# Another order of the same items on all five engines of a fused ViT block

## The edit

All five lists are permuted; every item of the old lists stands in the new ones, and HEAD_ORDER, the buffers and the instructions are untouched. The start of the lists, and a stretch from the middle and the end of TensorE's:

```diff
 PE_WORK = """
-warm_up2:0.0 tok:0.0 tok:0.1 turn_rel:0.0 x1t:0.0 tok:1.0 warm_up3:0.0 v1:0.0 qk1:0.0 v1:0.1 v1:0.2 v1:0.3
-qk1:0.1 score:a0.0 qk1:0.2 qk1:0.3 score:a0.1 qk1:0.4 score:a0.2 qk1:0.5 score:a0.3 turn_p:a0.0 score:a0.4
+warm_up2:0.0 turn_rel:0.0 tok:0.0 tok:0.1 x1t:0.0 warm_up3:0.0 tok:1.0 v1:0.0 qk1:0.0 qk1:0.1 score:a0.0 v1:0.1
+v1:0.2 qk1:0.2 score:a0.1 v1:0.3 qk1:0.3 score:a0.2 qk1:0.4 score:a0.3 turn_p:a0.0 score:a0.4 qk1:0.5 tok:1.1
...
-turn_p:f2.10 score:a5.5 score:a5.6 ft:3.0 score:a5.7 turn_p:f2.11 mix:a5.1 tok:7.0 turn_p:a5.3 ft:3.1
-turn_p:a5.4 mix:a5.2 mix:f2.10 score:f3.0 turn_p:a5.5 turn_p:a5.6 mix:a5.3 proj:3.0 ft:3.2 turn_p:a5.7 mix:a5.4
+score:a5.6 turn_p:f2.11 mix:a5.1 ft:3.0 turn_p:a5.3 score:a5.7 tok:7.0 ft:3.1 mix:a5.2 turn_p:a5.4 ft:3.2
+turn_p:a5.5 mix:f2.10 score:f3.0 mix:a5.3 mix:a5.4 proj:3.0 x1t:6.0 score:f3.2 turn_p:a5.6 mix:a5.5 turn_p:a5.7
...
-score:f7.10 turn_p:f7.8 mix:f7.6 turn_p:f7.9 proj:10.0 turn_p:f7.10 turn_p:f7.11 mix:f7.8 mix:f7.10
+turn_p:f7.5 ft:7.5 score:f7.8 turn_p:f7.6 proj:10.0 turn_p:f7.7 score:f7.10 turn_p:f7.8 mix:f7.4 mix:f7.6
+turn_p:f7.9 turn_p:f7.10 turn_p:f7.11 mix:f7.8 mix:f7.10 project_first:0.0 proj:11.0 proj:12.0
```

The first items of the other lists, before and after (cut to what is named; the lists go on):

```diff
 DVE_WORK
-positions:0.0 new_h:0.0 sum_distances:0.0 new_h:0.1 sum_distances:0.1 extend_distances:0.0 normalise1:0.0
+sum_distances:0.0 sum_distances:0.1 extend_distances:0.0 positions:0.0 new_h:0.0 new_h:0.1 w1_low:0.0
 ACT_WORK
-w1_high:0.0 split_hi1:0.0 w1_high:0.1 w1_high:0.2 qk_copy:0.0 v_copy:0.0 v_copy:0.1 qk_copy:0.1 qk_copy:0.2
+w1_high:0.0 w1_high:0.1 w1_high:0.2 split_hi1:0.0 qk_copy:0.0 qk_copy:0.1 v_copy:0.0 qk_copy:0.2 v_copy:0.1
 POOL_WORK
-rsqrt1:0.0 centre:0.0 scale:a0.0 scale:a0.1 scale:a0.2 scale:a0.3 centre:0.1 scale:a0.4 scale:a0.5
+rsqrt1:0.0 scale:a0.0 scale:a0.1 scale:a0.2 centre:0.0 scale:a0.3 scale:a0.4 centre:0.1 rsqrt1:1.0
 SP_WORK
-first_tok:0.0 load_x:0.0 first_pos:0.0 first_rel:0.0 first_wv:0.0 load_x:1.0 first_wq:0.0 first_wk:0.0
+load_x:0.0 first_rel:0.0 first_tok:0.0 first_pos:0.0 first_wv:0.0 first_wq:0.0 first_wk:0.0 load_x:1.0
```

More of the change, by code:

```diff
@@ new lines @@
+turn_p:a0.1 score:a0.5 turn_p:a0.2 mix:a0.0 mix:a0.1 score:a0.6 score:a0.7 turn_p:a0.3 turn_p:a0.4 mix:a0.2
+tok:2.0 x1t:1.0 mix:a0.3 mix:a0.4 turn_p:a0.5 tok:2.1 turn_p:a0.6 turn_p:a0.7 mix:a0.5 mix:a0.6 mix:a0.7 v1:1.0
+qk1:1.0 out:0.0 v1:1.1 qk1:1.1 score:a1.0 qk1:1.2 score:a1.1 qk1:1.3 score:a1.2 score:a1.3 v1:1.2 v1:1.3
+score:a1.4 turn_p:a1.0 qk1:1.4 qk1:1.5 turn_p:a1.1 turn_p:a1.2 score:a1.5 x2t:0.0 mix:a1.0 turn_p:a1.3
+score:a1.6 mix:a1.1 score:a1.7 qk2:0.0 qk2:0.1 turn_p:a1.4 mix:a1.2 turn_p:a1.5 v2:0.0 mix:a1.3 turn_p:a1.6
@@ new lines @@
+qk2:0.2 turn_p:a1.7 mix:a1.4 x1t:2.0 mix:a1.5 mix:a1.6 mix:a1.7 v1:2.0 v2:0.1 qk1:2.0 out:1.0 qk1:2.1 out:2.0
+tok:3.0 x2t:1.0 score:a2.0 qk1:2.2 qk2:1.0 score:a2.1 qk2:1.1 qk2:1.2 v1:2.1 score:a2.2 score:a2.3 v1:2.2 v2:1.0
+turn_p:a2.0 v2:1.1 tok:3.1 qk1:2.3 turn_p:a2.1 turn_p:a2.2 qk1:2.4 qk1:2.5 score:a2.4 score:a2.5 v1:2.3
+score:a2.6 score:a2.7 x2t:2.0 turn_p:a2.3 mix:a2.0 ft:0.0 mix:a2.1 qk2:2.0 v2:2.0 mix:a2.2 score:f0.0 ft:0.1
+ft:0.2 turn_p:a2.4 turn_p:a2.5 mix:a2.3 qk2:2.1 qk2:2.2 mix:a2.4 ft:0.3 turn_p:a2.6 score:f0.2 x1t:3.0
@@ new lines @@
+turn_p:a2.7 mix:a2.5 mix:a2.6 v2:2.1 mix:a2.7 turn_p:f0.0 turn_p:f0.1 score:f0.4 ft:0.4 out:3.0 v1:3.0 tok:4.0
+turn_p:f0.2 score:f0.6 mix:f0.0 x2t:3.0 tok:4.1 ft:0.5 turn_p:f0.3 turn_p:f0.4 qk2:3.0 qk2:3.1 score:f0.8
+turn_p:f0.5 turn_p:f0.6 qk2:3.2 qk1:3.0 score:f0.10 mix:f0.2 mix:f0.4 qk1:3.1 turn_p:f0.7 score:a3.0 v2:3.0
+turn_p:f0.8 qk1:3.2 v2:3.1 mix:f0.6 turn_p:f0.9 score:a3.1 qk1:3.3 score:a3.2 turn_p:f0.10 qk1:3.4 qk1:3.5
+turn_p:f0.11 turn_p:a3.0 score:a3.3 score:a3.4 mix:f0.8 mix:f0.10 score:a3.5 v1:3.1 v1:3.2 turn_p:a3.1 ft:1.0
@@ new lines @@
+v1:3.3 score:a3.6 turn_p:a3.2 turn_p:a3.3 mix:a3.0 mix:a3.1 score:a3.7 tok:5.0 mix:a3.2 turn_p:a3.4 score:f1.0
+mix:a3.3 ft:1.1 tok:5.1 x1t:4.0 turn_p:a3.5 turn_p:a3.6 proj:0.0 mix:a3.4 turn_p:a3.7 mix:a3.5 score:f1.2
+mix:a3.6 mix:a3.7 v1:4.0 turn_p:f1.0 ft:1.2 out:4.0 ft:1.3 turn_p:f1.1 ft:1.4 score:f1.4 out:5.0 x2t:4.0
+mix:f1.0 score:f1.6 ft:1.5 qk2:4.0 turn_p:f1.2 turn_p:f1.3 qk1:4.0 qk1:4.1 turn_p:f1.4 qk2:4.1 turn_p:f1.5
+v2:4.0 tok:6.0 score:f1.8 qk2:4.2 tok:6.1 turn_p:f1.6 v1:4.1 v2:4.1 score:f1.10 mix:f1.2 mix:f1.4 x2t:5.0
@@ new lines @@
+turn_p:f1.7 score:a4.0 qk1:4.2 turn_p:f1.8 v1:4.2 score:a4.1 score:a4.2 qk2:5.0 turn_p:f1.9 qk1:4.3 turn_p:f1.10
+mix:f1.6 mix:f1.8 turn_p:f1.11 score:a4.3 qk2:5.1 qk1:4.4 qk1:4.5 score:a4.4 turn_p:a4.0 v1:4.3 mix:f1.10
+qk2:5.2 score:a4.5 turn_p:a4.1 ft:2.0 score:a4.6 turn_p:a4.2 proj:1.0 score:a4.7 turn_p:a4.3 ft:2.1 turn_p:a4.4
+mix:a4.0 mix:a4.1 score:f2.0 x1t:5.0 mix:a4.2 mix:a4.3 ft:2.2 turn_p:a4.5 mix:a4.4 proj:2.0 turn_p:a4.6 mix:a4.5
+turn_p:a4.7 score:f2.2 v2:5.0 turn_p:f2.0 mix:a4.6 mix:a4.7 v1:5.0 ft:2.3 score:f2.4 ft:2.4 turn_p:f2.1
@@ new lines @@
+qk1:6.3 score:a6.3 qk1:6.4 mix:f3.8 mix:f3.10 qk1:6.5 turn_p:a6.0 score:a6.4 score:a6.5 turn_p:a6.1 qk2:8.2
+score:a6.6 v2:8.0 ft:4.0 turn_p:a6.2 turn_p:a6.3 score:a6.7 proj:4.0 v1:6.2 v1:6.3 score:f4.0 mix:a6.0 mix:a6.1
+turn_p:a6.4 mix:a6.2 ft:4.1 turn_p:a6.5 mix:a6.3 proj:5.0 turn_p:a6.6 turn_p:a6.7 x1t:7.0 mix:a6.4 ft:4.2
+score:f4.2 mix:a6.5 ft:4.3 mix:a6.6 mix:a6.7 v1:7.0 turn_p:f4.0 turn_p:f4.1 score:f4.4 ft:4.4 out:9.0 v2:8.1
+ft:4.5 turn_p:f4.2 score:f4.6 turn_p:f4.3 out:10.0 x2t:9.0 turn_p:f4.4 turn_p:f4.5 qk1:7.0 score:f4.8 qk2:9.0
@@ new lines @@
+qk2:9.1 qk2:9.2 mix:f4.0 mix:f4.2 score:f4.10 turn_p:f4.6 turn_p:f4.7 v2:9.0 qk1:7.1 qk1:7.2 score:a7.0
+turn_p:f4.8 mix:f4.4 mix:f4.6 turn_p:f4.9 score:a7.1 qk1:7.3 qk1:7.4 score:a7.2 turn_p:f4.10 turn_p:f4.11
+score:a7.3 v2:9.1 qk1:7.5 turn_p:a7.0 score:a7.4 score:a7.5 ft:5.0 turn_p:a7.1 mix:f4.8 mix:f4.10 score:a7.6
+v1:7.1 turn_p:a7.2 turn_p:a7.3 score:a7.7 v1:7.2 v1:7.3 score:f5.0 ft:5.1 ft:5.2 turn_p:a7.4 mix:a7.0 x2t:10.0
+mix:a7.1 mix:a7.2 turn_p:a7.5 mix:a7.3 proj:6.0 score:f5.2 turn_p:a7.6 mix:a7.4 mix:a7.5 turn_p:a7.7 turn_p:f5.0
@@ new lines @@
+mix:a7.6 mix:a7.7 score:f5.4 turn_p:f5.1 ft:5.3 out:11.0 turn_p:f5.2 ft:5.4 ft:5.5 score:f5.6 qk2:10.0
+turn_p:f5.3 qk2:10.1 qk2:10.2 score:f5.8 v2:10.0 turn_p:f5.4 v2:10.1 turn_p:f5.5 x2t:11.0 mix:f5.0 mix:f5.2
+score:f5.10 turn_p:f5.6 turn_p:f5.7 qk2:11.0 qk2:11.1 qk2:11.2 turn_p:f5.8 turn_p:f5.9 mix:f5.4 mix:f5.6 ft:6.0
+v2:11.0 turn_p:f5.10 turn_p:f5.11 ft:6.1 ft:6.2 mix:f5.8 mix:f5.10 score:f6.0 proj:7.0 proj:8.0 score:f6.2
+out:12.0 turn_p:f6.0 ft:6.3 ft:6.4 score:f6.4 turn_p:f6.1 v2:11.1 keep_warm:f6.2 x2t:12.0 turn_p:f6.2 ft:6.5
@@ new lines @@
+pt_copy:a1.2 split_hi2:0.0 exps:a1.4 pt_copy:a1.3 exps:a1.5 exps:a1.6 ctx_copy:a1.0 ctx_copy:a1.1 pt_copy:a1.4
+exps:a1.7 ctx_copy:a1.2 pt_copy:a1.5 ctx_copy:a1.3 pt_copy:a1.6 pt_copy:a1.7 ctx_copy:a1.4 split_hi1:2.0
+ctx_copy:a1.5 ctx_copy:a1.6 ctx_copy:a1.7 squares:0.0 qk_copy:2.0 qk_copy:2.1 squares:0.1 split_hi2:1.0
+qk_copy:2.2 exps:a2.0 v_copy:2.0 exps:a2.1 exps:a2.2 exps:a2.3 pt_copy:a2.0 squares:1.0 squares:1.1 qk_copy:2.3
+qk_copy:2.4 pt_copy:a2.1 qk_copy:2.5 exps:a2.4 v_copy:2.1 exps:a2.5 split_hi2:2.0 turned:0.0 pt_copy:a2.2
@@ new lines @@
+ctx_copy:a2.0 gate_exps:0.0 exps:a2.6 exps:a2.7 pt_copy:a2.3 ctx_copy:a2.1 ctx_copy:a2.2 turned:0.1 turned:0.2
+pt_copy:a2.4 exps:f0.0 exps:f0.1 ctx_copy:a2.3 ctx_copy:a2.4 pt_copy:a2.5 pt_copy:a2.6 turned:0.3 split_hi1:3.0
+pt_copy:a2.7 ctx_copy:a2.5 exps:f0.2 exps:f0.3 ctx_copy:a2.6 ctx_copy:a2.7 turned:0.4 exps:f0.4 exps:f0.5
+squares:2.0 pt_copy:f0.0 pt_copy:f0.1 split_hi2:3.0 pt_copy:f0.2 squares:2.1 turned:0.5 exps:f0.6 exps:f0.7
+pt_copy:f0.3 pt_copy:f0.4 ctx_copy:f0.0 pt_copy:f0.5 exps:f0.8 exps:f0.9 squares:3.0 qk_copy:3.0 ctx_copy:f0.2
@@ new lines @@
+pt_copy:a3.7 ctx_copy:a3.4 ctx_copy:a3.5 ctx_copy:a3.6 ctx_copy:a3.7 exps:f1.2 turned:1.2 exps:f1.3 turned:1.3
+pt_copy:f1.0 pt_copy:f1.1 turned:1.4 exps:f1.4 exps:f1.5 split_hi2:4.0 turned:1.5 pt_copy:f1.2 pt_copy:f1.3
+qk_copy:4.0 qk_copy:4.1 exps:f1.6 exps:f1.7 exps:f1.8 pt_copy:f1.4 ctx_copy:f1.0 squares:4.0 pt_copy:f1.5
+exps:f1.9 v_copy:4.0 squares:4.1 exps:f1.10 split_hi2:5.0 ctx_copy:f1.2 pt_copy:f1.6 exps:f1.11 qk_copy:4.2
+ctx_copy:f1.4 pt_copy:f1.7 pt_copy:f1.8 pt_copy:f1.9 qk_copy:4.3 pt_copy:f1.10 pt_copy:f1.11 exps:a4.0 exps:a4.1
@@ new lines @@
+exps:a4.2 qk_copy:4.4 ctx_copy:f1.6 ctx_copy:f1.8 qk_copy:4.5 pt_copy:a4.0 ctx_copy:f1.10 v_copy:4.1 exps:a4.3
+exps:a4.4 squares:5.0 pt_copy:a4.1 gate_exps:2.0 exps:a4.5 turned:2.0 pt_copy:a4.2 pt_copy:a4.3 exps:a4.6
+ctx_copy:a4.0 ctx_copy:a4.1 turned:2.1 pt_copy:a4.4 split_hi1:5.0 ctx_copy:a4.2 exps:a4.7 exps:f2.0 pt_copy:a4.5
+ctx_copy:a4.3 ctx_copy:a4.4 exps:f2.1 turned:2.2 ctx_copy:a4.5 pt_copy:a4.6 pt_copy:a4.7 exps:f2.2 pt_copy:f2.0
+exps:f2.3 ctx_copy:a4.6 ctx_copy:a4.7 turned:2.3 turned:2.4 exps:f2.4 exps:f2.5 pt_copy:f2.1 squares:5.1
@@ new lines @@
+pt_copy:f2.2 v_copy:5.0 qk_copy:5.0 exps:f2.6 exps:f2.7 pt_copy:f2.3 turned:2.5 exps:f2.8 split_hi2:6.0
```

(79 more changed lines are left out.)

289 lines of the change are left out of this document (73 added, 216 removed).

## The program it belongs to

```python
tokens = einsum('npd,hd->nph', patches(x), W) + b          # 196 patches of 768 pixels, DIM 192
h = concatenate([cls, tokens], axis=1) + pos_embed          # 197 rows an image
# attention 1: 8 heads of 96
q, k, v = (einsum('bse,hed->bhsd', layernorm(h), w) for w in (w_q, w_k, w_v))
attn = softmax(q @ k.T * 96 ** -0.5 + pos_bias(rel_emb))
h = h + einsum('bhsd,hde->bse', attn @ v, w_o)
# attention 2: 12 heads of 64, q and k layer-normed per head
x = layernorm(h)
q, k, v = split(x @ qkv_w + qkv_b)
o = softmax(norm(q) * 64 ** -0.5 @ norm(k).T) @ v
gates = [w0[0] * softmax(x @ wg1) * 2, w0[1] * top2(softmax(x @ wg))]  # w0 = 2 * softmax(x @ wg0)
h = h + (gates * o) @ proj_w + proj_b
```

## Baseline

| | before |
|---|---|
| median of 3 runs | 531.03 us |
| the profiled execution's span, slowest core | 529.4 us |
| spans of the 8 cores | 525.3 to 529.4 us |
| TensorE busy | 514.9 us (97%) |
| TensorE busy from 40 to 480 us | 439.3 of 440 us |
| TensorE's share of the chain of waits | 93% |
| TensorE weight loads busy | 458.2 us (87%) |
| ScalarE busy | 392.7 us (74%) |
| VectorE busy | 336.6 us (64%) |
| GpSimd busy | 238.5 us (45%) |

### One profiled run, no edit

The page is one execution under the profiler, slowest core; times in us unless marked ns, Lnnn a source line. Parts: engine busy times, 40 slices in busy tenths (PEclk is TensorE's granted clock), DMA queues, the critical chain, the costliest instruction groups (busy, mean ns, idle before and its releaser), DMA issues.

```text
span 529.4 us, 11788 instructions; the slowest of 8 cores (525.3 to 529.4 us)
## 1 busy us (share of the span) xinstructions
PE 514.9 (97%) x3773; PEld 458.2 (87%) x3773; DVE 336.6 (64%) x1179; ACT 392.7 (74%) x1312; POOL 238.5 (45%) x249
## 2 busy tenths in 40 slices
...
## 3 DMA queue, kind: packets, MB, share of 16 engines
...
## 4 chain that ended last, share of the span: by engine, by line
PE 93%; DMA 2%; DVE 2%; issue 1%; ACT 1%; POOL 1%; SPq 0%; DVEq 0%; POOLq 0%; ACTq 0%
PE bank_q L939 18%; PE bank_t L1081 11%; PE bank_q L1013 10%; PE bank_c L1103 8%; PE bank_s L1059 8%; PE bank_s L1070 7%; PE bank_c L1114 6%; PE bank_q L909 6%; PE bank_q L1032 5%; PE bank_q L950 5%; PE bank_q L1026 4%; DMA values<-in_w_k 2%; PE bank_s L893 2%; PE bank_t L1090 1%; PE bank_q L925 1%
## 5 line engine op out<-in xcount | busy, mean ns | idle before, releaser
L1687 POOL TENSOR_TENSOR prob<-prob,by_row 99x394 f32<-99x394 f32 x160 | 142.0, 891 | 201.3 <-DVE by_row L1568 109.2
L1235 ACT ACTIVATE probt<-bank_t 99x396 f32<-99x396 f32 x160 | 78.6, 506 | 19.6 <-PE bank_t L1081 17.4
L1225 ACT ACTIVATE prob<-bank_s,by_row 99x197 f32<-99x197 f32 x192 | 79.6, 430 | 17.8 <-DVE by_row L1554 13.9
L1081 PEld LDWEIGHTS bank_t<-ident,prob 99*99 99x99 f32 x640 | 72.5, 166 | 13.8 <-issue 10.5
L1081 PE MATMUL bank_t<-ident,prob 99*99 99x99 f32 x640 | 82.1, 256 | 0.2
L1554 DVE TENSOR_REDUCE by_row<-bank_s 99x2 f32<-99x394 f32 x96 | 51.9, 563 | 23.9 <-PE bank_s L1070 23.2
L1681 POOL TENSOR_TENSOR ss<-ss,eps_pow 128x12 f32<-128x12 f32 (+2 forms) x26 | 59.0, 2269 | 15.4 <-DVE ss L1466 15.3
L1225 ACT ACTIVATE prob<-prob,by_row 99x197 f32<-99x197 f32 x128 | 57.4, 454 | 5.8 <-DVE by_row L1546 5.3
L1546 DVE CUSTOM_DVE_ANT_0 prob<-bank_s,dist 99x197 f32<-99x197 f32 x128 | 41.0, 360 | 30.8 <-PE bank_t L1081 14.2
L1213 ACT ACTIVATE turned_qk<-bank_q,aff 128x197 f32<-128x197 f32 x96 | 44.4, 521 | 10.4 <-PE bank_q L1026 7.1
L1103 PE MATMUL bank_c<-probt,values 99*96 99x198 f32 (+1 forms) x256 | 51.1, 331 | 0.0
(11 more groups left out here) (143 smaller groups left out, 1195.5 us busy)
## 6 DMA issues: line engine op xcount, KB each, us to landing
...
```

What stands on the lines that cost most here:

```text
L1081: ins = nc.tensor.transpose(bank_t[n % BANKS_T][0:ROWS, kt_ * COLS + r * ROWS:kt_ * COLS + (r + 1) * ROWS], prob[n % 4][:, r, TILE_AT[kt_] ...
L1225: ins = nc.scalar.activation(prob[n % 4][:, r, 0:SEQ], a, ACT.Exp, bias=negmax[n % 4][:, r:r + 1], scale=-1.0 if head.att else 1.0, accum_ ...
L1235: nc.scalar.activation(probt[n % PROBTS][:, :, :].rearrange("p a n -> p (a n)"), bank_t[n % BANKS_T][0:ROWS, 0:2 * COLS], ACT.Copy).then_i ...
L1687: nc.gpsimd.tensor_tensor(pr, pr, rec[n % 4][:, :].unsqueeze(2).to_broadcast([ROWS, TILES, SEQ]), ALU.mult).then_inc(s_prob, 1)
```

## Measured

The kernel needs nearly the same time, 0.43% more.

The new order takes 533.28 us (median of 8 runs, 531.38 to 534.89) against 530.83 us: ratio 1.0043, interval 1.0031 to 1.0054. It is slower, by about 2.3 us, where 527 us had been predicted. The profiled execution took 533.41 us; its slowest core spans 531.6 us. In every execution the time lies 1.7 to 1.9 us above the longest span, so spans are compared with spans here, and the 529.4 us of before are a span, not that execution's own time.

What follows compares the result with a forecast made beforehand. The prediction took the kernel to be bound by TensorE, busy in all but 0.7 us of the 440 from 40 to 480 us. Its terms, middle, start and end, summed as 531 - 2 - 1 - 1 = 527 us, range 519 to 534.

Steps and rivals of the forecast that it cites:

- its middle keeps its length but for 2 us won by tighter packing: TensorE, 40 to 480 us: same matmuls, less switching between kinds of item as more are paired; 2 us, a guess.
- The start gains 1 us: 10 to 30 us: q and k weights land about 3 us earlier, image 1's tokens cost about 2 us later; net 1 us.
- The end gains 1 us: 480 to 500 us and from 515 us on: of 4.5 us idle TensorE, pairing may recover 1 us.
- The rival, waits of 0.1 us at all 160 heads and 547 us: Paired scores and transposes demand both banks at once, adding 16 us of TensorE waits; slower by over 2%: chance 0.05.

Runs made afterwards that it cites:

- run 12: Not a follow-up run: a numbered portion of the kernel's own work, whose items carry 12 in the lists (squares:12.1, variance:12.0); no time of its own.
- run 11: Not a follow-up run: a numbered portion of the kernel's own work, whose items carry 11 in the lists (normalise_qk:11.0, rsqrt_qk:11.0); no time of its own.

## Looking back

### Why the prediction was wrong

The prediction forecast 527 us from three gains: 2 us in the middle, 1 us at the start, 1 us at the end. The time rose from 530.83 to 533.28 us, inside the range of 519 to 534 us but on the other side of no change. The main cause is the last 50 us of the new lists, where TensorE waits twice for over 1 us and on most cores then loses half its clock. With the new order kept up to 440 us and the old one behind it, the kernel took 530.49 us, ratio 1.0000 [0.9986, 1.0013]; with the new last part alone behind the old order it took 534.44 us, ratio 1.0079 [1.0048, 1.011].

- **TensorE bounds the kernel, and its middle keeps its length but for 2 us won by tighter packing.** That it keeps its length was right, the 2 us were not there. Between items of TensorE's list in front of which both orders have done the same work, the new one takes 198.4 instead of 197.4 us (score a1.1 to f2.4), 186.6 instead of 187.6 us (to f5.10) and 24.9 instead of 25.3 us (to f6.6), on every core: 0.4 us won in 410 us. TensorE idles 2.0 us from 60 to 480 us instead of 0.7 us, because the new order waits 1.22 us for GpSimd's scaled probabilities at 122 us and 0.78 us for a copy of VectorE at 341 us. So its busy time did shrink by some 1.7 us, near the 2 us set down, and new waits, for which the sum had no term, took most of it back. What makes the matmuls pack tighter was not isolated.

- **The start gains 1 us.** The mechanism was right, the size wrong for the metric. The q and k weights did come earlier, and the first query-key product started at 28.66 instead of 30.36 us. But the embedding now starts behind the distance sums, and TensorE waits 4.35 us before the first transposes. On some cores it is at half clock twice, before and behind this wait. With the new start alone in front of the old order the mean span of the cores fell by 0.9 us and the slowest core's by 0.4 us, and the time did not change measurably (ratio 0.9994 [0.9982, 1.0006]). A gain had been counted for one core's trace, where the metric takes the worst of eight.

- **The end gains 1 us.** This is the step that failed. The prediction read the idle time at the end as something that pairs of items could fill, and put new waits and the clock there at nothing, the clock because the old kernel showed 1.00 in these stretches. From score f6.6 to the end the old order takes 49.9 us on all cores. The new one takes 51.6 to 51.8 us on the three cores that keep full clock, and up to 55.4 us on the five that are at half clock for 6.8 to 10.2 us between 490 and 503 us. On the slowest core that is 1.8 us of waits and sequence and 3.6 us of clock, 5.4 us in all, against 0.4 us won in the middle.

- **What the clock costs was shown by filling the waits.** With four idle matmuls in each of the two waits of 1.10 and 1.21 us and the order otherwise the same, no core fell to half clock in this stretch and all eight took 51.6 to 51.7 us for it. The ratio went from 1.0043 [1.0031, 1.0054] to 1.0021 [1.0001, 1.0041], which by itself is not clear of the noise. The Trainium skill, page "TensorE: Matmul & The Clock Gate", Part 1, says that the gate follows how busy the array has recently been, which these runs agree with: the same work with the gaps filled kept its clock. The page's section "Terms" puts the price at the throttled time times the part of the pulses that is held back; for 10.2 us at half clock that is an estimate of 5.1 us. The traces say 3.6 us, and they decide.

- **The rival, waits of 0.1 us at all 160 heads and 547 us.** Did not happen. From 60 to 480 us TensorE is idle for 2.0 us in the slowest core's trace, not 0.1 us at each head. The new waits came at single places: the two of the middle, and at the end 1.10 us before score f6.10, for ScalarE's exponentials, and 1.21 us before the transposes of f6.8.

What makes these two waits is partly known. Before the first one, ScalarE stands still for 1.24 us in front of its second square of run 12, until VectorE has reduced the first, and the exponentials for score f6.10 are queued behind that square:

```profile
485.00 0.84 ACT L1262 ACTIVATE late<-qk 98x768 f32<-98x768 f32 x1 [1.24 <-DVE ss L1462]
```

Moving VectorE's normalisation of run 11 in front of the copies that feed these squares made this worse (the wait 2.25 us, ratio 1.013), so the chain from VectorE's copies through ScalarE's squares to the exponentials does set the first wait. In the old order ScalarE stood still even longer before that square, 1.82 us, but TensorE's list had two groups of transposes (f6.6 and f6.7) in front of score f6.10, which the new list puts behind it, and it waited 0.57 us. That this makes the difference is read from the lists and not tested.

The second wait, before the transposes of f6.8 at 491.78 us, has two releasers close together:

```profile
482.80 8.12 POOL L1679 TENSOR_TENSOR ss<-ss,eps_pow 99x12 f32<-99x12 f32 x3
490.89 0.84 POOL L1685 TENSOR_TENSOR prob<-prob,by_row 99x394 f32<-99x394 f32 x1
...
490.62 0.34 ACT L1245 ACTIVATE late<-bank_c 128x197 f32<-128x197 f32 x1
490.85 0.88 ACT L1233 ACTIVATE probt<-bank_t 99x396 f32<-99x396 f32 x2
```

The transposes need GpSimd's scaling of f6.8, which stands behind three square-root items and ends at 491.73 us, and a bank that ScalarE frees with the first of its two probability copies. This copy stands behind a context copy, which in turn waits for the mix matmuls right in front of the transposes. In the kernel where GpSimd's square roots had been moved apart, the scaling came in time, and this wait was 0.92 instead of 1.21 us; the rest is then ScalarE's order. So that part of the move did shorten the wait by 0.3 us, which was buried under the longer first wait. Which of the five lists would have to go back to remove both waits was not tried, nor was any single list put back alone.
